# Mask rows loaded once and spread over the heads by VectorE; first loads issued from two engines; more warm-up matmuls

## What was changed

The row order in the operands changes: mask rows first (0 to 63), then the three slope rows, then the leading parts, then the lesser parts. One constant tile holds 67 rows of 896 bf16 elements (384 for the keys, 512 for the queries), and VectorE copies it into both operands for all heads. Only the query-side slopes, which differ by head, are still loaded in full. The small constants, the context and `wkv` are issued from ScalarE's queue and the rest from SyncE's, with both halves of `wq` early. The warm-up matmuls go from 8 to 14, and both transposes of the normed input stand before the key projections.

```diff
-R_ALIBI, N_ALIBI = len(LEAD) * D, 3
-R_MASK = R_ALIBI + N_ALIBI
-R_REST = R_MASK + 2 * QB
+R_MASK, N_MASK = 0, 2 * QB
+R_ALIBI, N_ALIBI = N_MASK, 3
+N_CONST = N_MASK + N_ALIBI
+R_LEAD = N_CONST
+R_REST = R_LEAD + len(LEAD) * D
...
+        rows = sb("rows", [N_CONST, KALL + NBLK * NJ * QB], BF16)
...
-            load(wq_sb[:, 0:KC, :], wq[:, 0:KC, :], wq_loaded[0])
+            for a in range(2):
+                load(wq_sb[:, KC * a:KC * a + KC, :], wq[:, KC * a:KC * a + KC, :], wq_loaded[a])
+            load(rows[0:N_MASK, :], c_rows[0:N_MASK, :], rows_loaded)
+            load(rows[N_MASK:N_CONST, :], c_rows[N_MASK:N_CONST, :], rows_loaded)
             for b in range(B):
-                load(ctx_sb[b][:, :, :], ctx_t[b, :, :, :], ctx_loaded[b])
-            load(small[:, :], c_small[:, :], small_loaded)
-            load(wkv_sb[:, :, :, :], wkv[:, :, :, :], wkv_loaded)
-            load(wq_sb[:, KC:2 * KC, :], wq[:, KC:2 * KC, :], wq_loaded[1])
-
-            def load_rows(b):
-
-                for lo, hi in ROW_CUTS:
-                    load(k_op[b][R_ALIBI + lo:R_ALIBI + hi, :, :], c_krows[lo:hi, :, :], rows_loaded[b])
-                    load(q_op[b][R_ALIBI + lo:R_ALIBI + hi, :, :, :], c_qrows[lo:hi, :, :, :], rows_loaded[b])
+                load(q_op[b][R_ALIBI:R_ALIBI + N_ALIBI, :, :, :], c_slopes[:, :, :, :], slopes_loaded[b])
+            load(k_op[1][R_MAX:R_MAX + N_MAX, :, :], c_ones[:, :, :], max_ones_loaded)
 
             for b in range(B):
-                load_rows(b)
-            load(k_op[1][R_MAX:R_MAX + N_MAX, :, :], c_ones[:, :, :], max_ones_loaded)
-
-            for b in range(B):
-                place_k(sp, b, LEAD, 0, (0, 1, 2), k_lead_loaded[b])
+                place_k(sp, b, LEAD, R_LEAD, (0, 1, 2), k_lead_loaded[b])
                 place_k(sp, b, REST, R_REST, (0, 1, 2), k_rest_loaded[b])
...
+            act.dma_start(small[:, :], c_small[:, :]).then_inc(small_loaded, 16)
+            for b in range(B):
+                act.dma_start(ctx_sb[b][:, :, :], ctx_t[b, :, :, :]).then_inc(ctx_loaded[b], 16)
+            act.dma_start(wkv_sb[:, :, :, :], wkv[:, :, :, :]).then_inc(wkv_loaded, 16)
             xn_copy(0)
             xn_copy(1)
...
+            def spread_rows(b):
+
+                if b == 0:
+                    dve.wait_ge(rows_loaded, 2 * 16)
+                k, q = rows[0:N_CONST, 0:KALL], rows[0:N_MASK, KALL:]
+                v.tensor_copy(k_op[b][0:N_CONST, :, :], k.unsqueeze(1).broadcast_to([N_CONST, NKV, KALL])).then_inc(rows_spread, 1)
+                v.tensor_copy(q_op[b][0:N_MASK].rearrange("r h n t -> r h (n t)"),
+                              q.unsqueeze(1).broadcast_to([N_MASK, NKV, NBLK * NJ * QB])).then_inc(rows_spread, 1)
...
             att_norm(0)
             att_norm(1)
+            spread_rows(0)
             k_rest_of(k_parts[:, 1, KB:], k_split[1])
             k_rest_of(k_rest[:, KB:], k_rest_ready)
             q_rest_of(q_parts[:, 1, :], q_split[1])
             q_rest_of(q_rest[:, :], q_rest_ready)
             last_part(k_split, k_parts, k_rest, k_rest_ready, KB)
             last_part(q_split, q_parts, q_rest, q_rest_ready)
+            spread_rows(1)
             for b in range(B):
                 for p in range(NPAIR):
                     maxima(b, p)
...
                 if p == 0:
-                    pe.wait_ge(rows_loaded[b], 2 * len(ROW_CUTS) * 16)
+                    pe.wait_ge(slopes_loaded[b], 16)
+                    pe.wait_ge(rows_spread, 2 * b + 2)
                     pe.wait_ge(k_lead_loaded[b], len(LEAD) * 16)
                     pe.wait_ge(q_lead_loaded[b], len(LEAD) * 16)
...
-            keep_warm(8)
+            keep_warm(14)
             project_q(0, range(NJ))
             transpose_xn(0)
+            transpose_xn(1)
             project_k(0)
-            transpose_xn(1)
             project_k(1)
```

More of the change, by code:

```diff
@@ L55 @@
 MAX_K = MAX_2ND + MAX_ROWS
-ROW_CUTS = [(N_ALIBI, N_ALIBI + 2 * QB), (0, N_ALIBI)]
 MASKED = -1e30
@@ L73, with program @@
 C_ALL = C_PICK + MAX_ROWS
-def program(nc, x, ctx_t, g, wq, wkv, wo, fwq, keys_t, down_t, up, c_small, c_krows, c_qrows, c_ones, c_iota, out):
+def program(nc, x, ctx_t, g, wq, wkv, wo, fwq, keys_t, down_t, up, c_small, c_rows, c_slopes, c_ones, c_iota, out):
     st = ExitStack()
@@ L196, in program @@
         wkv_loaded = sem("wkv_loaded")
-        rows_loaded = per_batch(sem, "rows_loaded")
+        rows_loaded = sem("rows_loaded")
+        slopes_loaded = per_batch(sem, "slopes_loaded")
+        rows_spread = sem("rows_spread")
         k_lead_loaded = per_batch(sem, "k_lead_loaded")
@@ L447, in _ @@
             first_parts()
-            place_q(act, 0, LEAD, 0, (0, 2, 1), q_lead_loaded[0])
+            place_q(act, 0, LEAD, R_LEAD, (0, 2, 1), q_lead_loaded[0])
             v_copy(0)
             v_copy(1)
-            place_q(act, 1, LEAD, 0, (0, 2, 1), q_lead_loaded[1])
+            place_q(act, 1, LEAD, R_LEAD, (0, 2, 1), q_lead_loaded[1])
             act.wait_ge(small_loaded, 16)
@@ L1153, in constants @@
     small[MAX_2ND:MAX_K, C_PICK:] = np.eye(MAX_ROWS)
-    krows = np.zeros((R_REST - R_ALIBI, KALL), np.float32)
-    krows[N_ALIBI:, 0:KB] = MASKED
+    rows = np.zeros((N_CONST, KALL + NBLK * NJ * QB), np.float32)
+    krows = rows[:, 0:KALL]
+    krows[R_MASK:R_MASK + N_MASK, 0:KB] = MASKED
     q = np.arange(QB)
@@ L1161, in constants @@
         keys, window = QB * m + np.arange(QB), (W_SSM, W_ATT)[a]
-        krows[:N_ALIBI, at:at + QB] = keys
+        krows[R_ALIBI:R_ALIBI + N_ALIBI, at:at + QB] = keys
         for blk in seen_by:
             delta = QB * blk + q[:, None] - keys[None, :]
-            first = N_ALIBI + QB * (blk % 2)
+            first = R_MASK + QB * (blk % 2)
             krows[first:first + QB, at:at + QB] = np.where((delta >= 0) & (delta < window), 0.0, MASKED)
-    krows = np.broadcast_to(krows[:, None, :], (R_REST - R_ALIBI, NKV, KALL))
+    qrows = rows[:, KALL:].reshape(N_CONST, NBLK, NJ, QB)
+    for blk in range(NBLK):
+        first = R_MASK + QB * (blk % 2)
+        qrows[first:first + QB, blk] = np.eye(QB)[:, None, :]
     slope = np.power(np.float32(2.0), (-8.0 * np.arange(NH, dtype=np.float32) / NH).astype(np.float32)).astype(np.float32)
-    qrows = np.zeros((R_REST - R_ALIBI, NKV, NBLK, NJ, QB), np.float32)
+    slopes = np.zeros((N_ALIBI, NKV, NBLK, NJ, QB), np.float32)
     rest = slope.reshape(NKV, NJ)
@@ L1174, in constants @@
         hi = rest.astype(bf).astype(np.float32)
-        qrows[part] = hi[:, None, :, None]
+        slopes[part] = hi[:, None, :, None]
         rest = rest - hi
-    for blk in range(NBLK):
-        first = N_ALIBI + QB * (blk % 2)
-        qrows[first:first + QB, :, blk] = np.eye(QB)[:, None, None, :]
     own = row[:, None] // 32 == np.arange(4)[None, :]
@@ L1183, in constants @@
     iota = np.concatenate([np.broadcast_to(np.arange(NK), (128, NK)), iota1], axis=1)
-    return {"c_small": small, "c_krows": krows.astype(bf), "c_qrows": qrows.reshape(R_REST - R_ALIBI, NKV, NBLK, NJ * QB).astype(bf),
+    return {"c_small": small, "c_rows": rows.astype(bf), "c_slopes": slopes.reshape(N_ALIBI, NKV, NBLK, NJ * QB).astype(bf),
             "c_ones": np.ones((N_MAX, NKV, KALL), bf), "c_iota": iota.astype(bf)}
```

## What the kernel has to compute

```python
# per batch: x [128, 256], ctx [128, 256]; 32 query heads and 8 key heads of 8
def attend(hidden, ctx):                       # hidden = layernorm(x)
    q = heads(concat([ctx, hidden]) @ Wq, 32)
    k, v   = heads(hidden @ Wk, 8), heads(hidden @ Wv, 8)
    ck, cv = heads(ctx @ Wsk, 8),   heads(ctx @ Wsv, 8)
    kcat, vcat = concat([rep(ck), rep(k)]), concat([rep(cv), rep(v)])
    scores = q @ kcat.T / sqrt(8) + slope[h] * (key_pos - query_pos)
    scores = where(mask, scores, -inf)         # causal; window 64 for ctx, 32 for hidden
    return softmax(scores) @ vcat @ Wo

x = x + tanh(g0) * attend(layernorm(x), ctx)
# FFN: product keys: top 8 of 128 for each of two halves and 4 heads, top 8 of the 64 pairs,
# experts e_down[i], e_up[i] out of 2048; hidden = silu(x . e_down) * relu(score)
x = x + tanh(g1) * ffn(layernorm(x))
```

## Baseline

| | before |
|---|---|
| time, median of 3 runs | 132.75 us (132.66 to 135.12) |
| the profiled execution: time; span of its slowest core | 132.56 us; 130.8 us |
| spans of the 8 cores | 127.8 to 130.8 us |
| PE, DVE, ACT, POOL busy | 108.7, 78.1, 31.2, 30.2 us |
| chain that ended last, by engine | PE 42%, DVE 37%, DMA 9%, issue 6% |
| mean granted TensorE clock, core 7 | 0.869 |

### One profiled run, no edit

The page is one execution under the profiler, slowest core; times in us unless marked ns, Lnnn a source line. Parts: engine busy times, 40 slices in busy tenths (PEclk is TensorE's granted clock), DMA queues, the critical chain, the costliest instruction groups (busy, mean ns, idle before and its releaser), DMA issues.

```text
span 130.8 us, 2699 instructions; the slowest of 8 cores (127.8 to 130.8 us)
## 1 busy us (share of the span) xinstructions
PE 108.7 (83%) x1134; PEld 92.3 (71%) x1134; DVE 78.1 (60%) x212; ACT 31.2 (24%) x67; POOL 30.2 (23%) x27
## 2 busy tenths in 40 slices
PE   7369891039999698999899999999996299999991
PEld 2067770037576576688897999999995299998880
DVE  5410260007786737539999999999999965034001
ACT  3001217500267236774232533000010000000000
POOL 6300046000910320100002999300039300000000
PEclk9999999555899999999999999955599955865899
DMA  3899957699999600000000000000000000000101
GB/s 76 218 163 242 212 130 152 123 240 310 378 313 308 197 20 4 5 3 5 0 0 0 0 5 0 0 3 0 5 0 0 0 0 0 0 5 0 40 0 40
DMA packets 6696, 10.45 MB, mean 80 GB/s; under 512 B 1070, under 2 KB 5166, under 8 KB 6294
## 3 DMA queue, kind: packets, MB, share of 16 engines
q1 hardware_dynamic: 5836, 9.47, 27.5%
q0 software_dynamic: 416, 0.41, 1.5%
q10 hardware_dynamic: 432, 0.39, 1.5%
HBM read 8.61 MB, written 0.26 MB: 68 GB/s over the span
## 4 chain that ended last, share of the span: by engine, by line
PE 42%; DVE 37%; DMA 9%; issue 6%; SPq 2%; ACT 1%; POOL 0%; DVEq 0%
PE m_ps L761 10%; PE m_ps L1051 9%; DMA shared<-k_parts 5%; PE m_ps L1042 5%; DVE shared L679 5%; DVE other L287 4%; PE s_ps L761 4%; DMA ctx_sb<-ctx_t 4%; DVE top_i L610 3%; DVE hs L692 3%; DVE top_s L601 2%; DVE probs L287 2%; DVE hots L679 2%; PE far_ps L1042 2%; PE o_ps L1042 2%
## 5 line engine op out<-in xcount | busy, mean ns | idle before, releaser
L1051 PE MATMUL m_ps<-up_sb,hs 128*128 128x256 f32 x64 | 17.5, 438 | 0.0
L1024 PE MATMUL s_ps<-xn_t,down_sb 128*128 128x128 f32 x128 | 16.8, 289 | 0.0
L1024 PEld LDWEIGHTS s_ps<-xn_t,down_sb 128*128 128x128 f32 x128 | 16.1, 204 | 0.4 <-issue 0.2
L1051 PEld LDWEIGHTS m_ps<-up_sb,hs 128*128 128x128 f32 x64 | 14.2, 227 | 2.3
L287 POOL TENSOR_TENSOR other<-shared,w_parts 128x1024 bf16<-128x1024 bf16 x4 | 11.1, 2810 | 2.2 <-DVE shared L676 2.2
L401 ACT ACTIVATE probs<-s_ps 128x512 f32<-128x512 f32 x16 | 9.2, 596 | 5.8 <-PE s_ps L761 5.5
L761 PE MATMUL m_ps<-shared 91*128 91x128 bf16 (+3 forms) x40 | 3.8, 260 | 8.2 <-issue 8.2
L761 PEld LDWEIGHTS m_ps<-shared 91*128 91x128 bf16 x40 | 3.4, 130 | 10.1 <-issue 10.0
L442 ACT ACTIVATE hs<-s_ps 128x512 f32<-128x512 f32 x8 | 4.8, 598 | 23.0 <-PE s_ps L1024 23.0
L1042 PE MATMUL m_ps<-probs,hots 128*128 128x64 bf16 x48 | 6.1, 304 | 3.4 <-DVE probs L287 3.4
L287 POOL TENSOR_TENSOR probs<-hots,w_parts 128x1024 bf16<-128x1024 bf16 x2 | 5.5, 2788 | 14.2 <-DVE hots L676 14.2
(11 more groups left out here) (152 smaller groups left out, 204.3 us busy)
## 6 DMA issues: line engine op xcount, KB each, us to landing
down_sb<-down_t SPq DMA_DIRECT2D x1, 2048.0 KB, 14.0
up_sb<-up SPq DMA_DIRECT2D x1, 2048.0 KB, 19.9
wq_sb<-wq SPq DMA_DIRECT2D x2, 256.0 KB, 5.8
shared<-c_qrows SPq DMA_DIRECT2D x1, 512.0 KB
other<-c_qrows SPq DMA_DIRECT2D x1, 512.0 KB
fwq_sb<-fwq SPq DMA_DIRECT2D x1, 512.0 KB, 9.1
shared<-c_krows SPq DMA_DIRECT2D x1, 384.0 KB
other<-c_krows SPq DMA_DIRECT2D x1, 384.0 KB
```

The lines of the kernel that those rows point to most:

```text
L1024: last = nc.tensor.matmul(s_ps[:, c % 2, i * T:(i + 1) * T], down_sb[:, k, a * NK:(a + 1) * NK], xn2_t[b][:, k, :], start=(k == 0), stop=( ...
L1051: last = nc.tensor.matmul(post_ps[b][:, 0:HID], hs[b][:, a, :], up_sb[:, a, :], start=(a == 0), stop=(a == NI1 - 1))
```

## A guess before measuring

Transfers were taken to bound the first 30 us. A gain of 5.2 us (copies as bound) or 6.3 (transfers), 1 for the clock and 0 to 0.5 for loads and warm-up made 6.2 to 7.8: 126.0 us, range 123.5 to 129.3.

## On the chip

Change in run time: +5.8%.

The changed kernel takes 140.39 us (median of 4 runs, 140.31 to 142.18); the kernel before took 133.94 us beside it. The ratio is 1.0577, 95% interval 1.0546 to 1.0608: slower by 5.8%, where 126.0 us was forecast. The profiled execution took 140.31 us, its slowest core's span is 138.5 us, and the spans of the cores run from 133.1 to 138.5 us.

A forecast was written before the change was run, and what follows sets the result against it.

The forecast's parts named there:

- Transfers bound the first 30 us: Kernel start: first score matmuls, at 28.22 us, wait for row loads and parts queued behind them; about 1.8 MB leaves that queue.
- The 2.6 us: Landing time of a small store, applied to the last lead store, issued by 19.84 us; scores end near 22.9, gain 6.3 us.
- VectorE's copies: Constant rows spread before the first maxima: 4.3 us a batch, the second ending near 24.0 us, gaining 5.2 us.
- The loads from two queues: Loads issued from two engines, together with the extra warm-up matmuls: worth 0 to 0.5 us.
- The clock: Granted clock, half from 23 to 33 us after TensorE's idle stretch, should stay whole with a shorter gap: 1 us.
- The strongest way to no gain: Second batch's copies take 8.6 us, maxima start at 28.3, later half clock takes 1 us: 132.5 us; no separate chance given.
- the sum: Total gain over the start of the kernel from copies or stores, clock, loads and warm-up: 6.2 to 7.8 us.

## Afterwards

### Why the prediction was wrong

The change was to take 1.8 MB of repeated mask rows out of SyncE's queue and to build them with VectorE, and the kernel became slower by 5.8%. The main cause: the first 38 us are bound by the 24 small stores that put the query and key parts into the operands, not by the mask loads, and the new row order makes those stores slower. With the row order alone, and everything else as before, the kernel was slower by 3.5% (ratio 1.0353, interval 1.0218 to 1.0488), and the load of the gates, which stands behind the key stores and marks their end, landed at 36.75 us instead of 32.45 (medians of the cores). The whole change came to 5.8% and 37.55 us. The row order is not all of it: in the changed kernel with its leading rows low again, but with eight zero rows and twice the copies, the time was 139.15 us, only 1.2 less, and the landing 36.6 us.

- "Transfers bound the first 30 us": right. The step that failed came next: that the 1.8 MB of mask rows were what the stores waited for, so that without them the last store of the leading parts would land 2.6 us after its issue. It was issued by 20.54 us and landed at 27.57, 7 us later, with no mask bytes in the queue. In the kernel before, the last mask packet ended at 20.3 us and the last packet of the key stores at 31.2; in the changed kernel, which issued its first key store at 15.35 us with nothing large ahead, they lasted until 35.4 (medians). With its masks cut to one head the kernel before took 17.8 us from the first query store to the gates' landing, against 16.75 with the masks in full, though there the clearing of the operands also held back its first key store, to 20.3 us. And in the changed kernel with its leading rows low, holding the key stores back by 4.65 us did not move the landing (36.45 against 36.6 us). The mask loads used time in which an earlier start of the key stores brought nothing. The 2.6 us were taken from a store of 4 KB at a time when the stores of the parts were over; those in question carry 48 and 64 KB, with three queues at work.
- Not seen at all: the new row order. The prediction took it as bookkeeping. It moves the leading parts from partitions 0-23 to 67-90, beside the lesser ones at 91-114. From the first query store to the gates' landing it took 16.75 us in the kernel before and 21.15 with the row order alone. Under the new loading, with the constants left out or cut to one head so that VectorE had no long copy, it took 17.4 and 18.1 us with the leading rows low and 21.45 with them at 67; counted from the first key store, which the clearing held back in these kernels, 18.8 and 18.7 against 21.35. With the copies in place the difference all but goes: 20.25 us in the changed kernel, 19.85 with its leading rows low. Why stores take longer when all of them go to rows 67 to 114 is shown by no run; the runs show only that they do (21.15 us for 16.75 with the row order alone).
- VectorE's copies: forecast 4.3 us a batch and as the bound, measured 2.1 us (20.30 to 22.39 us for batch 1), and TensorE waited for stores until 27.57.
- The loads from two queues were put at a gain of 0 to 0.5 us. They cost: the projections started at 9.97 us instead of 7.58 on the slowest cores. TensorE's last wait there is for the context, 5.9 us in flight instead of 4.5, beside both halves of `wq` (8.4 us instead of 5.8); which of the moved loads is to blame was not tried. The first query store was issued at 17.3 us instead of 15.7 (medians), but over five kernels with these loads it came at 15.8 to 17.3 us, so the cost is anything from 0.1 to 1.6 us.
- The clock: it was to gain 1 us by a shorter gap. TensorE's gap at 20 us stayed (7.3 us idle against 8.2, with a granted clock of 0.50 from 24 to 33 us in both; that a much shorter gap keeps it whole was an estimate that no run here shows), and a new gap of 2.8 us came at 35 us, with the granted clock at half (0.50) from 39 to 54 us, where it had been whole (1.00). The stretch from the bulk of the scores to the first outputs took 3.0 us more than before. With 14 warm-up matmuls laid over the idle time at 35 us the changed kernel took 137.82 us, 2.6 us less. Its trace shows 2.1 us less from the gates to the first outputs, but also stores that started 1.5 us earlier, so the share of the clock is not settled.
- The sum of the loss: the bulk of the scores, which wait for the stores and the gates, started 4.9 us later, the stretch behind it, most of it at half clock, took 3.0 us more, and 7.7 us are found between the two spans. Of the landing's 5.1 us (32.45 to 37.55), 1.6 are the later start in this profile and 3.5 the longer stores.
- The strongest way to no gain was named as slow copies. That was the wrong rival: the copies ran faster than forecast, and what was lost was lost on the stores. (The repetition over 8 heads is seven eighths of the mask bytes, not four fifths; no term of the sum hangs on it.)

What stays open: why the changed kernel with its leading rows low, eight zero rows and four copies a batch gains so little. Its stores took 19.85 us, where the same rows without constants took 18.1, though on those cores whose query stores started by 17.0 us the latter took 18.7 to 20.0 as well. So it is also open how much of the 5.8% the row order is in the changed kernel itself. GpSimd's three stores took 3.49 us to issue there, beside four of VectorE's copies, and 1.67 in the kernel before and in the three changed kernels with the constants cut to one head or left out. That this is the cause was not tried by itself. Nor was it tried to give the stores other sizes or fewer queues, or to have the old rows with the copies and nothing else new.

### What to carry to other kernels

Before bytes are taken out of a queue, look at what stands behind them: if those transfers still end late when started early, the bytes were never the bound. Leaving most of the bytes out for one trial, which serves for its times alone, tells this before anything is rewritten (here 17.8 us for the stores, against 16.75 with the bytes), and a wait of a few us in front of the transfers, which is one line, tells what an early start is worth (here nothing: the gates landed at 36.45 us with it and at 36.6 without). A change of row order in SBUF is a change of the transfers into those rows (here 21.15 us for 16.75), to be timed alone like any other part. And when a wait grows, add what TensorE's clock does after it: here the stretch behind the wait took another 3 us on top of 5, most of it at half clock (0.50 granted).

### What the runs showed of the hardware

- 24 stores from SBUF to SBUF, 1.38 MB in all (12 of 48 KB and 12 of 64 KB), took 16.75 to 21.45 us from the first query store to the landing of the load behind them, some 64 to 82 GB/s as worked out from these, while the loads behind them ran at 398 GB/s once they were through (changed kernel, 39 to 42 us). Starting SyncE's share 4.65 us earlier, in the changed kernel with its leading rows low, did not help: the gates landed at 36.6 us, against 36.45 with the later start.
- The busy share of the DMA engines says little about their rate: 1.12 at 110 GB/s and 1.08 at 342, both from 30 to 33 us; in the first case 50 GB/s were stores of the parts in packets of 768 and 1024 bytes, in the second 12.
- A bf16 copy that repeats a row over eight heads took 0.95 us for 3072 elements a partition and 1.22 for 4096, 3.2 and 3.4 elements a ns, twice the 1.7 of the copy that the forecast used (1.23 us for 2048), which repeats the innermost element. Split into parts of 32 to 35 partitions, each copy took as long as the whole of 67 and 64 (3072 elements twice in 1.94 us, 4096 twice in 2.46).
- GpSimd's issue of three stores took 1.67 us in the kernel before and in the three changed kernels with no long copies, 2.26 beside two VectorE copies and 3.49 beside four.
- In the changed kernel with its leading rows low, holding the key stores back by 4.65 us let the query stores of ScalarE's queue end at 29.1 us instead of 33.5, while the key stores ended at 34.7 either way (last packets, medians).
